# Two PSUM results of the last two batches exchange banks in a four-layer conditional network

**Profile.** One profiled execution on the slowest core, in us unless ns is written; L12 is line 12 of the kernel. 1 busy time (PEld: TensorE's weight loads), 2 busy tenths in 40 slices (PEclk: granted clock), 3 DMA queues, 4 the chain that ended last, 5 costly groups with the idle time before them and its releaser, 6 DMA issues.

```text
span 84.5 us, 1614 instructions
## 1 busy us (share of the span) xinstructions
PE 73.6 (87%) x384; PEld 58.8 (70%) x384; DVE 57.9 (69%) x268; ACT 42.4 (50%) x131; POOL 42.3 (50%) x94
## 2 busy tenths in 40 slices
PE   4999999997999999999999999987699956759900
PEld 4998877765869778986889688944587744647600
DVE  0100535869397789679867978793799899379990
ACT  0000064536806772975598378819866894442000
POOL 6420417543100565897398439646965036019820
PEclk9999999999999999999999999999999999999975
DMA  0888899997999999972003000300030000300072
GB/s 0 246 256 209 262 343 406 393 390 209 246 266 246 390 405 398 388 282 89 0 8 124 0 0 0 124 4 0 0 124 0 0 0 8 124 0 0 0 274 98
DMA packets 7098, 13.34 MB, mean 158 GB/s; under 512 B 802, under 2 KB 1058, under 8 KB 7090
## 3 DMA queue, kind: packets, MB, share of 16 engines
q1 hardware_dynamic: 5776, 10.73, 37.6%
q10 hardware_dynamic: 1314, 2.52, 8.9%
HBM read 11.13 MB, written 2.11 MB: 157 GB/s over the span
## 4 chain that ended last, share of the span: by engine, by line
PE 48%; DVE 18%; SPq 12%; DMA 7%; issue 6%; ACT 5%; POOL 1%; DVEq 0%
PE ps_v L317 14%; PE ps_l L306 8%; PE ps_y L403 7%; DMA wt_sb<-w_dram 7%; PE ps_p L356 6%; PE ps_sd L366 6%; SPq L219 4%; DVE x_fm L519 3%; PE ps_y L377 3%; DVE stats L530 3%; SPq L228 3%; ACT n_tm L714 2%; DVE out_dve L571 2%; DVE centred L561 2%; SPq L246 2%
## 5 line engine op out<-in xcount | busy, mean ns | idle before, releaser
L317 PE MATMUL ps_v<-wt_sb,x_fm 128*128 128x320 f32 x64 | 19.5, 435 | 0.3 <-POOL wt_sb L818 0.3
L317 PEld LDWEIGHTS ps_v<-wt_sb,x_fm 128*128 128x128 f32 x64 | 11.2, 190 | 3.7 <-POOL wt_sb L818 0.5
L843 POOL TENSOR_TENSOR scaled<-n_tm,gc_sb 128x256 f32<-128x256 f32 x12 | 8.5, 730 | 7.7 <-ACT n_tm L714 7.7
L306 PE MATMUL ps_l<-x_fm,w_sb 128*128 128x256 f32 x48 | 11.4, 381 | 0.0
L366 PE MATMUL ps_sd<-x_fm,wt_sb 128*128 128x257 f32 x32 | 9.0, 403 | 2.0 <-DVE x_fm L519 2.0
L834 POOL TENSOR_TENSOR rstd<-veps,half_neg 128x2 f32<-128x2 f32 x7 | 4.9, 702 | 11.1 <-DVE veps L539 11.1
L830 POOL TENSOR_TENSOR x3c<-x_tm,gc_sb 128x256 f32<-128x256 f32 x10 | 7.1, 729 | 6.5 <-ACT x_tm L709 6.5
L519 DVE SCALAR_TENSOR_TENSOR x_fm<-ps_t,ps_p,own 128x128 f32<-128x128 f32 x32 | 9.2, 349 | 1.4 <-ACT own L700 1.4
L306 PEld LDWEIGHTS ps_l<-x_fm,w_sb 128*128 128x128 f32 x48 | 9.0, 190 | 1.3
L818 POOL TENSOR_TENSOR wt_sb<-wt_sb,ident 128x256 f32<-128x256 f32 x8 | 5.8, 726 | 7.7 <-DMA wt_sb<-w_dram 7.7
L356 PE MATMUL ps_p<-prob_t,v_tm 128*128 128x129 f32 x64 | 9.0, 284 | 0.0
(11 more groups left out here) (86 smaller groups left out, 137.5 us busy)
## 6 DMA issues: line engine op xcount, KB each, us to landing
wt_sb<-w_dram SPq DMA_DIRECT2D x8, 257.5 KB, 6.3
w_sb<-w_dram SPq DMA_DIRECT2D x8, 257.0 KB, 5.3
gc_sb<-table_dram SPq DMA_DIRECT2D x8, 256.0 KB, 6.9
wt_sb<-w_dram SPq DMA_DIRECT2D x5, 321.0 KB, 5.5
out_dram<-out_tm SPq DMA_DIRECT2D x6, 256.0 KB, 2.0
x_fm<-xT_dram ACTq DMA_DIRECT2D x4, 256.0 KB, 5.0
wt_sb<-w_dram ACTq DMA_DIRECT2D x3, 321.0 KB, 5.7
x_fm<-xT_dram SPq DMA_DIRECT2D x3, 256.0 KB, 5.8
```

What stands on the lines that cost most here:

```text
L306: mm = nc.tensor.matmul(l0_bank[b][:, m * SEQ:(m + 1) * SEQ], w0_sb[b][:, k * DIM + m * P:k * DIM + (m + 1) * P], x0_fm[b][:, k, :], start ...
L317: mm = nc.tensor.matmul(ps_v[:, s * 512:s * 512 + V_COLS], x1_fm[b][:, k, s * P:(s + 1) * P], wt_sb[b][:, k * V_COLS:(k + 1) * V_COLS], st ...
L843: nc.gpsimd.tensor_tensor(scaled[b][:, s, :], n_tm[b][:, s, :], gc_sb[b][:, 0:DIM], ALU.mult).then_inc(scaled_ready, 1)
```

**Old kernel.**

- time, median of 3 runs: 86.64 us (86.17 to 86.69)
- time of the profiled execution: 86.26 us
- its span in the profile: 84.5 us
- granted clock of TensorE, mean: 0.982
- busy: TensorE matmul / weight load: 73.6 us (87%) / 58.8 us (70%)
- busy: VectorE / ScalarE / GpSimd: 57.9 us / 42.4 us / 42.3 us

**Reference program.**

```python
x = x + (x @ W0[id0] + b0[id0])                           # layer 0
a = tanh(x @ W1 + b1) @ v                                 # layer 1: one score per token
p = softmax(where(mask[id1], a, -1e30))                   # prefix, postfix or cloze mask
x = x + (p @ x) / count(mask)
x = x + (x @ W2[id2].T + b2[id2])                         # layer 2
z = relu(x @ Wd[id3] + bd[id3])                           # layer 3: adapter
y = x + z @ Wu[id3] + bu[id3]
x = x + (y - mean(y)) * rsqrt(var(y) + 1e-5) * g[id3] + b[id3]
```

**Change tried.** The adapter's result of batch 6 (`LAST - 1`) moves from `ps_y` to `ps_l0`, and the residual of batch 7 from `ps_l0` to `ps_y`. Two waits of TensorE change with them: the transposes of batch 6 wait for VectorE's last read of the scores of batch 7, instead of ScalarE's normalisation of batch 5; the transposes of the last residual wait for that normalisation, instead of the scores. The order of the first loads is the same before and after.

```diff
         scores = [ps_l0[:, 0:SEQ] if b == LAST else ps_sd[:, 0:SEQ] for b in range(BATCHES)]
-        y_blocks = [[(ps_v if b == LAST else ps_y)[:, s * n:s * n + DIM] for s in range(TB)]
+        y_bank = [ps_v if b == LAST else ps_l0 if b == LAST - 1 else ps_y for b in range(BATCHES)]
+        y_blocks = [[y_bank[b][:, s * n:s * n + DIM] for s in range(TB)]
                     for b, n in ((b, 512 if b == LAST else DIM) for b in range(BATCHES))]
-        residual_last = ps_l0
+        residual_last = ps_y
...
             def x3_to_tm(b):
                 if b == LAST:
                     pe.wait_ge(vtm_ready, all_of(b))
+                elif b == LAST - 1:
+                    pe.wait_ge(nmask_ready, all_of(LAST, TB))
                 elif b > 0:
                     pe.wait_ge(ntm_ready, all_of(b - 1, TB))
...
             def last_residual_to_tm():
-                pe.wait_ge(nmask_ready, all_of(LAST, TB))
+                pe.wait_ge(ntm_ready, all_of(LAST - 2, TB))
...
             def residual(b):
...
-                nc.vector.tensor_tensor(x3c[b][:, :, :], ps_y[:, :].rearrange("p (s d) -> p s d", s=TB),
+                nc.vector.tensor_tensor(x3c[b][:, :, :], y_bank[b][:, :].rearrange("p (s d) -> p s d", s=TB),
```

**Estimate beforehand.** No engine is full near the end; a chain of waits through TensorE, ScalarE and VectorE sets the time. Of 0.8 us won at the transposes, 0.45 to 0.5 us reaches adapter_up(6) and everything behind: 86.2 us, range 85.8 to 86.7.

**After the run.** Change in run time: -0.89%.

The changed kernel takes 85.84 us (median of 12 runs) beside 86.63 us for the kernel before on the same occasion (12 runs): ratio 0.9911, 95% interval [0.9887, 0.9935], 0.56 to 0.98 us faster (the interval times 86.63 us). The profiled execution took 85.62 us with a span of 83.9 us; the one before took 86.26 us with 84.5 us. Medians are over all runs; the ratio leaves out disturbed ones, some 1.5 us longer at a granted clock near 0.97, which both kernels have.

The account below looks back on a forecast made before the run.

Parts of the forecast that it names:

- The way from the wait to the end: Batch 6 transposes follow adapter_down(6) at about 70.8 instead of 71.59 us; VectorE's order leaves adapter_up(6) 0.45 to 0.5 us earlier.
- The new waits cost nothing: Batch 6 transposes' wait for VectorE's last masked row ends at about 67.84 us; the last residual's normalisation is long finished.
- All that comes behind moved rigidly: Behind adapter_up(6), batch 6 statistics, x3 of batch 7, last adapter and last stores move by the same 0.45 to 0.5 us.
- The rival: Transposes writing PSUM during other banks' reads, plus swapped banks, stretch accesses beyond the 0.45 us won: about 87.0 us; no separate chance.
- the gain carried to adapter up: Residual starts at about 71.9 instead of 72.35 us, so adapter_up(6) starts at about 72.7 instead of 73.19 us: 0.45 to 0.5 us.

**Why the prediction was right, and where its size was off.**

**Main cause: shown.** The kernel is faster because TensorE's four transposes of batch 6 no longer wait for ScalarE's normalisation of batch 5, which ended at 71.54 us and kept TensorE idle for 0.69 us. This brings TensorE's adapter-up matmuls of batch 6, and all that hangs on them, 0.51 us forward. With both results in their new banks but that wait put back, the kernel took 86.37 us, ratio 1.0021 [0.9996, 1.0046] to the kernel before; the changed kernel took 85.81 us on the same chip, ratio 0.9936 [0.9911, 0.9961]. The idle time of 0.69 us also came back in the trace.

**The way from the wait to the end.** The prediction said that the transposes would start about 0.8 us earlier, and that of this only 0.45 to 0.5 us would reach adapter up of batch 6, because VectorE, in its program order, comes to the residual (the copy of x3 out of PSUM) only at about 71.9 us. The mechanism was right: relative to adapter up of batch 5 the transposes start 0.86 us earlier (4.11 us behind it instead of 4.97 us), and adapter up of batch 6 0.51 us earlier (6.06 instead of 6.57 us). The other 0.35 us is off the path. A variant in which the transposes wait for VectorE's pooling weights of batch 7 had them 0.66 us later than in the changed kernel and adapter up only 0.31 us later; the same 0.35 us was hidden. It took 86.08 us, ratio 0.9968 [0.9944, 0.9992], too close to both sides to decide by the time alone; here the trace decides. The Trainium skill, "PSUM — Partial Sum Buffer", "Engine vs sequencer instructions", says that the queues of ScalarE and VectorE are strictly first in, first out; this trace agrees, since the residual starts at 71.74 us, right behind the start of the bias (L529, 71.68 us), although its input was written by 71.23 us.

**The new waits cost nothing**, as the prediction said. VectorE's last masked row of batch 7, the new condition of the transposes, is done at 67.73 us, 2.9 us before they start at 70.63 us. The transposes of the last residual, now in `ps_y`, follow the ones ahead of them without idle time.

**All that comes behind moved rigidly**, as the prediction said: from adapter up of batch 6 to the end of the last output it is 9.09 us before and 9.08 us after.

**The rival** (the overlap of the earlier transposes with the readers of other banks stretches accesses, 87.0 us) didn't happen. The overlap is there: in the changed kernel ScalarE reads `ps_y` for the normalisation from 70.42 to 71.44 us while the transposes write `ps_l0` from 70.63 to 71.23 us. The normalisation takes 1.02 us, as before. The residual takes 0.69 us from either bank and the statistics 0.76 us. The transposes, at 0.66 us before, take 0.60 us where they follow other work without a gap.

**The size was a little low.** The forecast took 0.45 us off the median and gave 86.2 us, with a range of 85.8 to 86.7 us. The first comparison measured 85.84 us, near the lower end, and 0.79 us (0.56 to 0.98 us) off, an interval that holds neither the 0.45 us nor the 0.51 us of the traces. The term that was a little low is the last one, the gain carried to adapter up. The forecast put the residual behind the end of the bias, at 71.9 us. It starts 0.06 us after the start of the bias, at 71.74 us, or 71.84 us on the time scale of the trace before, which runs 0.10 us later. (The forecast's end of the residual, 72.55 us, should also read 72.6 us by its own terms, 71.9 + 0.69.) The term measured 0.51 us, and the sum would be 86.1 us with it. Of the rest of the 0.79 us, the first two traces have 0.10 us ahead of the change, and no other stretch has any. In a second comparison (10 runs of the changed kernel beside 34 of the kernel before) the changed kernel gained 0.34 to 0.77 us, which holds the 0.51 us. Two traces of the unaltered kernel before differ by 0.26 us already at TensorE's first token block (10.10 and 9.84 us), which is of the size of what is missing. That such scatter made up the difference of the first comparison is argued and not shown, so the cause of that part stays open.

**What to carry to other kernels.**

When two stages share a PSUM bank, look in the trace for the wait in which the next writer stands idle for the last reader, and look for a bank whose last reader is long done at that time; here such a bank stood free for 2.9 us. Then price the gain at the next join (the instruction that needs both paths) and not at the wait: an earlier start of 0.86 us became 0.51 us, because the consumer had other work in its own order up to 71.7 us. Measure slack from start to start of dependent instructions. Here the residual starts 1.11 us behind the transposes and needs 0.76 us from their start when it waits for them, so 0.35 us is slack. Counted by the transposes' recorded duration of 0.60 us it would look like 0.51 us, as the hand-over between the engines is left out.

The wait itself can't just be dropped: the Trainium skill, "PSUM — Partial Sum Buffer", "PSUM bank collisions raise a hardware error", has the rule to guard PSUM by bank and quadrant and not by address; no run here tried to do without.

**What was not expected of the hardware.**

Two executions of one unaltered program reach the first token block 0.26 us apart (9.84 and 10.10 us), and the distance is kept (66.37 and 66.62 us at adapter up of batch 5, 82.04 and 82.28 us at the end of VectorE's last output). The traces don't settle where it comes from. In one trace of the changed kernel, TensorE's first layer waits for the landing of its first weights (start us, duration us, instructions, idle before and its releaser):

```profile
6.40 1.97 PE L308 MATMUL ps_l<-first_sb,w_sb 128*128 128x256 f32 x8 [0.71 <-DMA w_sb<-w_dram]
```

But the two traces of the kernel before, which are 0.26 us apart, record no such wait. In them the first layer follows TensorE's warm-up matmuls (L408), whose record is 5.46 us long in one and 5.16 us in the other:

```profile
1.06 5.46 PE L408 MATMUL ps_y<-ones 128*128 128x128 f32 x24 [1.06 <-POOL ones L787]
6.57 1.97 PE L306 MATMUL ps_l<-first_sb,w_sb 128*128 128x256 f32 x8
...
10.10 2.32 PE L317 MATMUL ps_v<-wt_sb,x_fm 128*128 128x320 f32 x8
```

```profile
1.06 5.16 PE L408 MATMUL ps_y<-ones 128*128 128x128 f32 x24 [1.06 <-POOL ones L787]
6.31 1.97 PE L306 MATMUL ps_l<-first_sb,w_sb 128*128 128x256 f32 x8
```

Both the landing of the first load and the warm-up are thus candidates; no run isolated either.

A change worth 0.5 us can thus be sized from the traces, from stage to stage, more finely than from two medians.
